# Second attention: mask products on quarters of the array, and the score products of two passes interleaved by head

## What was changed

A second mask, `mask_x`, is `mask_k` with its upper and lower 64 rows exchanged. Each diagonal mask is written by two products of a 64 by 64 identity on the rows of its own head, one for each half of the output partitions, in place of one product over the full array. And in each step the score products are issued in the order pass two head 0, pass one head 1, pass one head 0, pass two head 1; the maxima are taken in the same order as the products of pass one. All four mask products of a step stay ahead of the scores.

```diff
@@ constants, vector @@
         dve.wait_ge(s_fillm, 4)
-
+        dve.tensor_copy(K["mask_x"][0:P // 2, :], K["mask_k"][P // 2:P, :])
+        dve.tensor_copy(K["mask_x"][P // 2:P, :], K["mask_k"][0:P // 2, :])
         dve.wait_ge(s_e, 1)
...
@@ -1550,10 +1551,11 @@
 
 
 
-    ident, ident_r, ident_b, mask_q, mask_k = (K[x] for x in ("ident", "ident_r", "ident_b", "mask_q", "mask_k"))
+    ident, ident_r, ident_b, mask_q, mask_k, mask_x = (K[x] for x in ("ident", "ident_r", "ident_b", "mask_q", "mask_k", "mask_x"))
     qkv, ctx = K["qkv"], K["ctx"]
     HALF, BANKS, RING, LAG, TRIPLE = NT // 2, 3, 6, 4, 3
     ROWS, MROW, PAIR = 64, 3 * HD1, 2
+    CROSSED = (1, 0)
     ex = [[mem.sb(f"ex{c}{j}", [P, 512]) for j in range(GS1)] for c in range(RING)]
     qa = [mem.sb(f"qa{e}", [P, NT, PAIR, P], F32R) for e in range(2)]
     ka = [mem.sb(f"ka{e}", [P, NT, P], F32R) for e in range(2)]
@@ -1648,22 +1650,22 @@
                     tr = pe.transpose(fill_ps[:, cols].bitcast(F32R), qa[g % 2][:, place(tile), p, :], ident_r[:])
             tr.then_inc(s_fill, 1)
 
-        def pass1(g, p, c):
+        def pass1(g, p, c, heads=CROSSED):
 
             i, lo, n, used = P1[c]
             if c == 0:
                 pe.wait_ge(*FREED["q", g, p, 0 if g == 0 and p == 0 else 1])
             if c == EARLY and g == 0 and p == 0:
                 pe.wait_ge(*FREED["q", 0, 0, 1])
-            for h in range(2):
-                at = 2 * (NP1 * (PAIR * g + p) + c) + h
+            for h in heads:
+                at = 2 * (NP1 * (PAIR * g + p) + c) + CROSSED.index(h)
                 rows = slice(ROWS * h, ROWS * h + MROW)
                 pe.wait_ge(s_max, at + 1)
                 mm = pe.matmul(p1_ps[at % BANKS][:, 0:n], qt[g % TRIPLE][p][rows, i * P:(i + 1) * P],
                                kt[g % TRIPLE][rows, lo:lo + n], start=True, stop=True)
                 mm.then_inc(s_p1, 1)
 
-        def pass2(g, n):
+        def pass2(g, n, heads=(0, 1)):
             s, p = ORDER[n]
             h2, k, lo, first = P2[s]
             diag = k * P - h2 * 512
@@ -1671,12 +1673,15 @@
                 pe.wait_ge(*FREED["m", g, p, 0])
             if s == HALF:
                 pe.wait_ge(*FREED["m", g, p, 1])
-            if diag >= 0:
+            if diag >= 0 and heads[0] == 0:
                 for h in range(2):
                     at = 2 * (STEPS * g + n) + h
+                    rows = slice(ROWS * h, ROWS * h + ROWS)
                     pe.wait_ge(s_exp, at + 1)
-                    pe.matmul(p2_ps[at % BANKS][:, diag:diag + P], ident_b[:], mask_k[:], start=True, stop=False, skip_group_check=True)
-            for h in range(2):
+                    for half, masks in enumerate((mask_x, mask_k) if h else (mask_k, mask_x)):
+                        pe.matmul(p2_ps[at % BANKS][half * ROWS:(half + 1) * ROWS, diag:diag + P], ident_b[rows, rows], masks[rows, :],
+                                  start=True, stop=False, skip_group_check=True)
+            for h in heads:
                 at = 2 * (STEPS * g + n) + h
                 rows = slice(ROWS * h, ROWS * h + ROWS)
                 pe.wait_ge(s_exp, at + 1)
@@ -1705,9 +1710,11 @@
                     if x[0] == n:
                         fill(x)
                 if g >= 0:
-                    pass2(g, n)
+                    pass2(g, n, (0,))
                 if g + 1 < G1 and (g >= 0 or n >= EARLY):
                     pass1(g + 1, n // NP1, n % NP1)
+                if g >= 0:
+                    pass2(g, n, (1,))
                 if g >= 0:
                     for s in weigh_at(n):
                         weigh(g, s)
@@ -1838,8 +1845,8 @@
 
         def maxima(g, p, c):
             i, lo, n, used = P1[c]
-            for h in range(2):
-                at = 2 * (NP1 * (PAIR * g + p) + c) + h
+            for h in CROSSED:
+                at = 2 * (NP1 * (PAIR * g + p) + c) + CROSSED.index(h)
                 dve.wait_ge(s_p1, at + 1)
                 scores, best = p1_ps[at % BANKS][:, 0:used], mx[p][:, h, place(i), lo // 512:lo // 512 + 1]
                 if i * P < lo + used:
...
```

More of the change, by code:

```diff
@@ L2093, in program @@
         K = {"ident": sb("ident", [P, P]), "ident_r": sb("ident_r", [P, P], F32R), "ident_b": sb("ident_b", [P, P], BF16),
-             "mask_q": sb("mask_q", [P, P], BF16), "mask_k": sb("mask_k", [P, P], BF16), "scal": sb("scal", [P, 3, H0]),
+             "mask_q": sb("mask_q", [P, P], BF16), "mask_k": sb("mask_k", [P, P], BF16), "mask_x": sb("mask_x", [P, P], BF16), "scal": sb("scal", [P, 3, H0]),
              "ls_iaw": T["ls_iaw"], "ls_hws": T["ls_hws"],
```

## What the kernel has to compute

```python
def _L1_attn_ref(x, Wq, Wk, Wv, Wo):
    H, G = (32, 8)
    GS = H // G          # 4
    HD = D // H          # 16
    q = (x @ Wq.T).reshape(b, s, G, GS, HD)
    k = (x @ Wk.T).reshape(b, s, G, HD)
    v = (x @ Wv.T).reshape(b, s, G, HD)
    scores = jnp.einsum('bqgjd,bkgd->bgjqk', q, k) / np.sqrt(HD)
    mask = qpos[:, None] < qpos[None, :]
    scores = jnp.where(mask, -jnp.inf, scores)
    w = jax.nn.softmax(scores, axis=-1)
    ctx = jnp.einsum('bgjqk,bkgd->bqgjd', w, v).reshape(b, s, D)
    return ctx @ Wo.T

x = x + _layernorm(_L0_attn_ref(_layernorm(x), ...))
x = x + _layernorm(_L0_ffn_ref(_layernorm(x), ...))
x = x + _layernorm(_L1_attn_ref(_layernorm(x), ...))
x = x + _layernorm(_L1_ffn_ref(_layernorm(x), ...))
```

## Where the time went without the edit

| | |
|---|---|
| time, median of 3 runs | 3260.03 us (3257.33 to 3261.77) |
| profiled execution: its own time | 3268.54 us |
| its span in the profile | 3266.6 us |
| PE busy (matmuls) | 3084.0 us, 94% |
| PEld busy (weight loads) | 2490.4 us, 76% |
| DVE busy | 2132.7 us, 65% |
| ACT busy | 1576.3 us, 48% |

### Its profile

The page is one execution under the profiler, slowest core; times in us unless marked ns, Lnnn a source line. Parts: engine busy times, 40 slices in busy tenths (PEclk is TensorE's granted clock), DMA queues, the critical chain, the costliest instruction groups (busy, mean ns, idle before and its releaser), DMA issues. The chain is left out here.

```text
span 3266.6 us, 51263 instructions
## 1 busy us (share of the span) xinstructions
PE 3084.0 (94%) x18400; PEld 2490.4 (76%) x18400; DVE 2132.7 (65%) x5251; ACT 1576.3 (48%) x2551; POOL 76.0 (2%) x156
## 2 busy tenths in 40 slices
PE   6999999999998999989979999999999989998899
PEld 6999999987777444357879999999878764444687
DVE  5777777776665677454547777777767656774535
ACT  4555555553232566632335555555532325666322
POOL 0000000000001011000000000000000010110000
PEclk8999999999999798879989999999999997999899
DMA  1000000012420000032110000000124200000321
GB/s 55 20 20 19 19 19 19 20 49 62 111 82 23 1 1 1 1 102 86 62 33 21 20 19 19 19 19 20 49 62 117 79 20 1 1 1 1 103 68 55
DMA packets 119016, 122.60 MB, mean 38 GB/s; under 512 B 24640, under 2 KB 82752, under 8 KB 118848
## 3 DMA queue, kind: packets, MB, share of 16 engines
q1 hardware_dynamic: 118848, 120.39, 12.4%
HBM read 103.59 MB, written 16.78 MB: 37 GB/s over the span
## 5 line engine op out<-in xcount | busy, mean ns | idle before, releaser
L663 PE MATMUL heads0b_fill<-heads0b_w,xT_hi 128*128 128x384 f32 x1024 | 266.0, 340 | 11.6 <-DVE heads0b_w L937 11.6
L663 PE MATMUL heads0a_fill<-heads0a_w,xT_hi 128*128 128x384 f32 x1024 | 266.5, 341 | 1.0 <-DVE xT_lo L299 1.0
L702 PEld LDWEIGHTS heads0b_agg_ps<-heads0b_vn,heads0b_attn 128*128 128x128 f32 x2048 | 244.9, 193 | 14.8 <-DVE heads0b_attn L980 5.4
L702 PE MATMUL heads0b_agg_ps<-heads0b_vn,heads0b_attn 128*128 128x128 f32 x2048 | 251.1, 277 | 5.2 <-DVE heads0b_attn L980 3.0
L702 PEld LDWEIGHTS heads0a_agg_ps<-heads0a_vn,heads0a_attn 128*128 128x128 f32 x2048 | 243.1, 191 | 16.6 <-DVE heads0a_attn L980 7.3
L702 PE MATMUL heads0a_agg_ps<-heads0a_vn,heads0a_attn 128*128 128x128 f32 x2048 | 249.6, 276 | 6.3 <-DVE heads0a_attn L980 4.0
L980 DVE TENSOR_TENSOR heads0b_attn<-heads0b_aff 128x1024 f32<-128x1024 f32 x128 | 156.7, 1225 | 112.3 <-PE heads0b_agg_ps L702 67.7
L980 DVE TENSOR_TENSOR heads0a_attn<-heads0a_aff 128x1024 f32<-128x1024 f32 x128 | 156.8, 1225 | 111.9 <-PE heads0a_agg_ps L702 68.2
L663 PEld LDWEIGHTS heads0b_fill<-heads0b_w,xT_hi 128*128 128x128 f32 x1024 | 184.7, 190 | 13.4 <-DVE heads0b_w L937 12.1
L663 PEld LDWEIGHTS heads0a_fill<-heads0a_w,xT_hi 128*128 128x128 f32 x1024 | 184.7, 190 | 3.0 <-DVE xT_lo L299 1.2
L663 PE MATMUL heads0b_fill<-heads0b_w,xT_lo 128*128 128x384 f32 x512 | 172.5, 337 | 0.0
(11 more groups left out here) (526 smaller groups left out, 7303.5 us busy)
## 6 DMA issues: line engine op xcount, KB each, us to landing
heads0a_w_raw<-in_Wkv SPq DMA_DIRECT2D x15, 384.0 KB, 4.1
heads0b_w_raw<-in_Wkv SPq DMA_DIRECT2D x15, 384.0 KB, 4.0
gu0a_raw_gu<-in_gu_words SPq DMA_DIRECT2D x11, 512.0 KB, 4.6
gu0b_raw_gu<-in_gu_words SPq DMA_DIRECT2D x11, 512.0 KB, 4.6
out0a_wo_raw<-in_Wo SPq DMA_DIRECT2D x16, 256.0 KB, 4.0
out0b_wo_raw<-in_Wo SPq DMA_DIRECT2D x16, 256.0 KB, 4.3
heads0a_w_raw<-in_Wqg SPq DMA_DIRECT2D x15, 256.0 KB, 3.4
heads0b_w_raw<-in_Wqg SPq DMA_DIRECT2D x15, 256.0 KB, 3.3
```

The costliest lines, as they stand in the source:

```text
L663: mm = pe.matmul(out, xT[x][:, k, j * P:(j + 1) * P], w[y][:, k, :], start=(k == 0 and (x, y) == PAIRS[0]), stop=(k == KD - 1 and (x, y) = ...
L702: mm = pe.matmul(agg_ps[:, t, :], attn[j % 2][:, t * P:(t + 1) * P], vn[e][:, j, :], start=(j == 0 and t % HALF == 0), stop=(j == NT - 1), ...
```

## Expected

The prediction took TensorE's sequence of products to bound the second attention. Cheaper masks save 18 us, the order's gain is taken back, 15 us are kept: 3260 - 15 = 3245 us, range 3222 to 3270 us.

## Measured

Change in run time: +1.2%.

The changed kernel takes 3302.12 us (median of 4, 3294.12 to 3304.13) against 3259.06 us before (median of 4, 3257.33 to 3261.77): ratio 1.0123, 95% interval [1.0107, 1.0139]. It is 43 us slower; the forecast was 15 us faster, with a range that ended at 3270 us. The profiled execution took 3303.66 us, its span is 3301.6 us.

A forecast was written before the change was run, and what follows sets the result against it.

The forecast's parts named there:

- What shortens TensorE's own sequence shortens the stage nearly one for one.: Second attention: ACT and DVE wait mostly for products, so TensorE's own sequence of products bounds the stage.
- The saving of 18 us, 0.07 us for each of 256 pairs of masks: Diagonal steps: four overlapping quarter-array products take about 0.15 us before scores start, against 0.22 us for two full-array ones.
- The crossed order, a few microseconds either way: Score order: DVE's earlier first scores gain a few microseconds, taken back by diagonal steps' waits for both exponentials and more instructions.
- The other side, 0.06 us more on each step by late maxima and issue cost, 3283 us: Late DVE holds ACT too, four small products cost more to issue: 23 us over 384 steps; slower by over 0.2% 0.23.

## Afterwards

### Why the prediction was wrong

**The main cause.** The change makes the kernel 43 us slower (3259 to 3302 us) because the quarter-array mask products let TensorE's granted clock fall more often to 1.2 GHz. In the medians of the runs the mean granted clock is 0.9345 with the change and 0.954 without, that is 432 us and about 300 us at the lower level. A turn of the second attention takes 37.2 us at full clock and 40.7 us with 10.2 us of it at the lower level, so each microsecond there costs about 0.35 us (an estimate): 132 x 0.35 = 46 us, enough for the whole loss. At equal clock a turn was as long with the change as without it (39.4 against 39.5 us, means of the turns with 6.8 us at the lower level). With the quarter-array masks alone the kernel took 3305 us, at the same clock of 0.935; with the crossed order alone 3265 us, ratio 1.0020 [0.9999, 1.0040]. When the quarter-array masks alone were changed again, so that each mask's two products kept their 64 rows but covered all 128 columns of the array, the clock was back at 0.9535 and the kernel took 3238 us.

**"What shortens TensorE's own sequence shortens the stage nearly one for one."** Right in direction: ACT and DVE wait for TensorE, and a shorter sequence shortened the turns. Nearly one for one it was not: masks written by halves of the rows let the scores start 0.12 us earlier in each of a turn's 16 diagonal steps, 1.9 us in all, and a full-clock turn became 0.9 us shorter. And it held the clock fixed. This is the step that failed: the sum had no term for the granted clock, though the profile of the kernel before shows it below full just in this stage. PE was busy 95% of the span with the change and 94% before, so the busy share gave no warning; a quarter-array product is 255 ns of busy time, a full-array one 241 ns. The Trainium skill, page "TensorE: Matmul & The Clock Gate", section "Part 1: The HAM clock gate", says that the throttled state is the default and that activity releases it. One run agrees in direction: with the mask products left out the time at the lower level rose from 299 to 370 us. No run here shows what counts as activity. With as many mask products, and PE busy 94 to 95% of the span each time, the time at the lower level was 429 us for quarters, 324 us for halves by columns (128 rows, 64 columns) and 301 us for halves by rows (64 rows, 128 columns).

**The saving of 18 us, 0.07 us for each of 256 pairs of masks.** Mis-sized. It came from the 0.22 us between the first of a pair of masks and the first score, less 0.15 us estimated for the quarters. In a kernel that leaves out the masks a full-clock turn took 35.4 us in place of 37.2 us, so a pair costs only 0.11 us and all of them 29 us. Of this the quarters saved nothing that the turns show: the four products did overlap, but the scores still began 0.17 to 0.18 us after them, 0.04 us and not 0.07 us earlier than with full-array masks. With masks on 64 rows and 128 columns, divided like the scores, they began 0.02 to 0.03 us after the last one, and a turn was 0.9 us shorter. The Trainium skill, page "TensorEngine Tiling (Array Packing)", section "Key Properties", says that a change of the tiling mode drains TensorE. The gaps fit this: from the last mask to the first score it is 0.15 to 0.18 us for full-array masks, column halves and quarters, which divide the array in another way than the scores, and 0.02 to 0.03 us for row halves, which divide it in the same way.

**The crossed order, a few microseconds either way.** Right. It saved 0.2 us of a full-clock turn, and with the order changed alone the kernel took 3265 us against 3258 us, a difference within the noise. But it too went with a somewhat lower clock, 333 against 299 us at the lower level, which the prediction didn't consider.

**The other side, 0.06 us more on each step by late maxima and issue cost, 3283 us.** The direction was right and the mechanism wrong: at equal clock the turns were no longer than before. The chance of 0.23 for a slower kernel rested on a reason that didn't happen.

**What stays open.** Why the quarters lower the clock isn't shown. Without masks the time at the lower level was 370 us, between the 299 us of full-array masks and the 429 us of quarters, and with full-array masks issued ahead of the quarters it was 410 us. So neither more work, nor fewer small products, nor the share of the array that the masks cover orders all the runs. In the traces of the three kernels with quarters 188 to 192 us at the lower level lie outside the turns, where the work is the same, against 163 to 173 us in the other five; one trace of each can't say whether this follows from the masks. Row halves were tried with the scores in the old order only.

### What to carry to other kernels

Read the granted clock stage by stage before pricing a change to a stage that already runs below full clock, and compare equal pieces of work at equal clock: only that parts a slower sequence from a slower clock. When full-array helper products are to be made cheaper, try first a form that still covers the whole array between its parts and divides it as the products that follow do; in this kernel the form with both was the only form of the masks that was faster than before. Price such a product by a run without it, not by the distance between two starts in the timeline.

### What the hardware showed beyond this

- A microsecond at the lower of the two clocks cost about 0.35 us in this stage, where ACT and DVE share the loop, not half of one. With the quarter-array masks alone, the first turn of the second entry ran wholly at 1.2 GHz and took 52.5 us; the first turn of the first entry took 45.5 us with 33 us of it at the lower level. Carried on to none, that gives about 34 us at 2.4 GHz (an estimate), a factor of about 1.6 and not 2.
- Removing work can cost clock: with 512 mask products less the time at the lower level was 370 us in place of 299 us.
- Executions of one kernel differ by their clock: in the 13 beside the row-half masks the kernel before took 3246 to 3274 us, with mean granted clocks of 0.960 to 0.947, at about 0.3 us for each microsecond at the lower level.
